# Another order in the context stage: exponentials one image ahead, two groups scaled before the first eviction, the context copied two images back

## The chip, the cores and the metric

The kernel runs on one core of one Trainium2 chip. The core has five engines that run side by side and meet only through semaphores and DMA: TensorE (PE, with its weight loads shown apart as PEld), VectorE (DVE), ScalarE (ACT), GpSimd (POOL) and SyncE (SP, which here only issues DMAs). The metric is the device time of the whole program in microseconds (us).

## What is computed

One block of a vision transformer over 128 images of 196 tokens, hidden size 192, 12 heads of 16: patch embedding, layer norm, attention with fake quantization, a residual with batch normalization, and a feed-forward part with experts for six tokens. The change touches one stage of the attention alone, the product of attention and values. The lines of the reference around it:

```python
def fake_quant(x, bits=8):
    qmax = float(2 ** (bits - 1) - 1)
    scale = jnp.maximum(jnp.max(jnp.abs(x)), 1e-08) / qmax
    return jnp.clip(jnp.round(x / scale), -qmax, qmax) * scale
...
scores = fake_quant(jnp.einsum('bhqd,bhkd->bhqk', q, k) / jnp.sqrt(jnp.float32(Dh)))
attn = fake_quant(jax.nn.softmax(scores, -1))
ctx = jnp.einsum('bhqk,bhkd->bhqd', attn, v)
ctx = ctx.transpose(0, 2, 1, 3).reshape(B, S, D)
ctx = fake_quant(ctx)
```

A scale of `fake_quant` needs the largest value over all 128 images, so each stage runs over all images, leaves its result in memory outside the core, and the next stage begins when the scale is known.

## The kernel before

`phase_context` runs over the 128 images (`b`). An image's scores, as 8-bit integers, are 19 tiles of 128 rows by 196 (`T = 19`), handled in three groups of 8, 8 and 3 tiles (`FIRST`, `TILES`; the group's number is `k`). For every image and group:

- **ACT, `exps(b, par, k)`** turns the integers `n` of a group into exponentials `ex`, one instruction for a group. `ex` has one buffer, so group k of an image may be written only when DVE and POOL have read group k of the image before.
- **DVE, `attend(b, par, k)`, and POOL,** scale the exponentials of a group tile by tile into 16-bit integers `at` (line 1079, one instruction for a tile). `POOLED` says how many tiles of each group POOL takes, the last ones; DVE takes the rest. POOL's factors come from `af_now`, which DVE copies for each image in `place_af`; POOL's first group of an image waits for it. POOL begins every group with a tiny operation (`c_idle`, line 1237).
- **PE, `turn(b, par, k)`,** transposes a group of `at` into one of two PSUM slots, which alternate from group to group. It waits for both scalers, and for the eviction that emptied the slot two groups before.
- **The evictions** bring the transposed groups to `atT` in SBUF: DVE's `evict(b, par, 0)` (two instructions, line 1271), `evict(b, par, 1)` (line 1275), `evict(b, par, 2)` (lines 1279 and 1282), and ACT's `evict(b, par)` (line 1132), which takes one bank of group 1.
- **PE, `context(b, par)`,** multiplies `atT` by the values `vi` (line 1206). ACT's `copy_context` (lines 1141, 1142) brings the product to `cx`, DVE's `search` (line 1290) finds its largest value, and SP stores it.
- **SP** loads `n` and `vi` of image b + 2 into the buffers of image b (two of each).

The order on every engine is written out by hand, in each block's `body(b, par, left)`, and `images` runs it (two images peeled at the start, a loop of two images a turn, two peeled at the end). For image b it is before:

- ACT: `exps(b, 2)`, `evict(b)`, `exps(b+1, 0)`, `copy_context(b-1)`, `exps(b+1, 1)`.
- DVE: `attend(b, 1)`, `evict(b, 0)`, `attend(b, 2)`, `place_af(b+1)`, `evict(b, 1)`, `attend(b+1, 0)`, `search(b-1)`, `evict(b, 2)`.
- PE: `turn(b, 0)`, `turn(b, 1)`, `context(b-1)`, `turn(b, 2)`.
- POOL: groups 0, 1, 2 of image b.

Of the kernel before, what the change touches and what calls it, by code (L numbers as in the profile page):

```python
# [1042 lines left out]
def phase_context(p):  # L1043
# [1 line left out]
    nc, d, B = p.nc, p.dram, p.B  # L1045
    T = 19
    FIRST, TILES = (0, 8, 16), (8, 8, 3)
    POOLED = (4, 4, 1)
    SHIFT = 128.0
    with ExitStack() as ctx:  # L1050
        def sb(name, shape, dt=F32):
# [15 lines left out]

        n_loaded, vi_loaded = parity_sems(p, "c_n_loaded"), parity_sems(p, "c_vi_loaded")
        cx_stored = parity_sems(p, "cx_stored")
        exp_ready, at_ready, at_turned = p.sem("c_exp_ready"), p.sem("at_ready"), p.sem("at_turned")  # L1070
        atT_by_act, atT_by_dve = p.sem("atT_by_act"), p.sem("atT_by_dve")
        at_by_pool, af_placed = p.sem("at_by_pool"), p.sem("af_placed")
        pick_ready, context_ready = p.sem("c_pick_ready"), p.sem("context_ready")
# [11 lines left out]
        with nc.Block() as block:  # L1085
            @block.sync
            def _(sp):
                clear_ended(p, sp)
                give(sp, *((s, 16) for s in cx_stored))

                def load_n(b, par):
                    sp.dma_start(n[:, par, :].bitcast(I32), row(d["n"], b)).then_inc(n_loaded[par], 16)

                def load_vi(b, par):
                    sp.dma_start(vi[:, par, :], row(d["vi"], b)).then_inc(vi_loaded[par], 16)

                for b in range(2):
                    load_n(b, b)
                    load_vi(b, b)

                def body(b, par, left):
                    if left >= 2:
                        sp.wait_ge(exp_ready, done(3 * b + 2))
                        load_n(b + 2, par)
                        sp.wait_ge(context_ready, done(b))
                        load_vi(b + 2, par)
                    sp.wait_ge(cx_copied, done(b))
                    sp.dma_start(row(d["ctx"], b), cx[:, par, :]).then_inc(cx_stored[par], 16)

                images(sp, B, body)  # L1110
                for s in cx_stored:
                    sp.wait_ge(s, 8 * B + 16)

            @block.scalar
            def _(act):
                give(act, (exp_ready, 2), (cx_copied, 2), (atT_by_act, 2))

                def exps(b, par, k):
                    u = 3 * b + k
                    if k == 0:  # L1120
                        act.wait_ge(n_loaded[par], landed(b, par))
                    if not is_first(b):
                        act.wait_ge(at_ready, u)
                        act.wait_ge(at_by_pool, u)
                    mine = slice(FIRST[k] * S, (FIRST[k] + TILES[k]) * S)
                    nc.scalar.activation(ex[:, mine], n[:, par, mine], ACT.Exp, scale=p.col("neg_s_unit")).then_inc(exp_ready, 1)  # L1126

                def evict(b, par):

# [15 lines left out]
                exps(0, 0, 1)  # L1145

                def body(b, par, left):
                    exps(b, par, 2)
                    evict(b, par)
                    if left:  # L1150
                        exps(b + 1, 1 - par, 0)
                    if not is_first(b):
                        copy_context(b - 1, 1 - par)
                    if left:
                        exps(b + 1, 1 - par, 1)

                images(act, B, body, lead=2)
                copy_context(B - 1, (B - 1) % 2)

            @block.tensor  # L1160
            def _(pe):
# [60 lines left out]
            def _(pool):  # L1222
# [4 lines left out]
                def body(b, par, left):  # L1227
                    for k in range(3):
                        u = 3 * b + k
                        pool.wait_ge(exp_ready, done(u))  # L1230
# [16 lines left out]
            def _(dve):  # L1247
# [6 lines left out]

                def attend(b, par, k):
                    u = 3 * b + k
                    dve.wait_ge(exp_ready, done(u))
# [41 lines left out]

                def body(b, par, left):  # L1300
                    attend(b, par, 1)
                    evict(b, par, 0)
                    attend(b, par, 2)
                    if left:
                        dve.wait_ge(at_by_pool, 3 * b + 2)
                        place_af(b + 1, 1 - par)
                    evict(b, par, 1)
                    if left:
                        attend(b + 1, 1 - par, 0)
                    if not is_first(b):  # L1310
                        search(b - 1, 1 - par)
                    evict(b, par, 2)

                images(dve, B, body, lead=2)
                search(B - 1, (B - 1) % 2)
# [888 lines left out]
```

## Time and profile before

| | us |
|---|---|
| median of 3 runs | 5277.63 |
| lowest and highest | 5274.87, 5278.62 |
| the profiled execution's own time | 5276.52 |
| its span | 5274.7 |
| context stage in it: first exponential starts | 2569.6 |
| last copy of a context starts | 3817.4 |

The profile is of one execution. Its time is 1.8 us more than its span, and 1.1 us under the median. Five engines stand in it with their busy time; the waits between them are inferred from semaphores. A timeline row that merges several instructions (x4) gives the start of the first and the time to the end of the last. On DVE and ACT the end of an instruction overlaps the start of the next by some tens of nanoseconds, so the distance of two starts, not the duration, is what an instruction takes from its engine.

### The profile page before, as it was taken

The numbers are of one execution on the slowest core, as the hardware profiler recorded it, in microseconds if no ns is written. First come the engines' busy times: TensorE is split into PE (matmuls) and PEld (weight loads), VectorE is DVE, ScalarE is ACT, GpSimd is POOL, SyncE is SP. The second block draws the span as 40 slices with busy tenths as digits, with TensorE's granted clock in tenths as the row PEclk, the third lists the DMA queues.
The fourth block names the chain that finished last, engine by engine and source line by source line (L and its number), as shares of the span: only waits on it lengthen the run. The fifth ranks groups of instructions, "written<-read, shape, count | busy, mean of one in ns | idle before, by whom it ended". The sixth has DMA issues, their size and how long they took to land. (4 is left out here: it accounts for less than half of the span.)

```text
span 5274.7 us, 102371 instructions
## 1 busy us (share of the span) xinstructions
PE 2785.6 (53%) x24731; PEld 2183.0 (41%) x24731; DVE 4104.0 (78%) x7705; ACT 3396.0 (64%) x8434; POOL 1597.8 (30%) x3464
## 2 busy tenths in 40 slices
PE   5888864444222222222355555555565006999998
PEld 5777751111000000000245454454443005888887
DVE  5666669999999999999766666666644997888883
ACT  4666655555699999999555555555466774655663
POOL 5655531111101000101255555555500002333330
PEclk9999985555555555555555555555555557999998
DMA  5776767777322222222233333333287773222221
GB/s 194 250 243 242 247 196 196 193 193 194 109 85 86 85 86 83 85 88 86 68 96 94 99 93 97 93 97 95 91 238 227 209 200 97 72 72 72 79 73 48
DMA packets 421242, 692.59 MB, mean 131 GB/s; under 512 B 41696, under 2 KB 265056, under 8 KB 414688
## 3 DMA queue, kind: packets, MB, share of 16 engines
q1 hardware_dynamic: 414128, 614.82, 39.6%
q10 hardware_dynamic: 7056, 77.07, 3.9%
q8 instruction: 27, 0.44, 0.0%
q14 instruction: 31, 0.25, 0.0%
HBM read 379.64 MB, written 312.08 MB: 131 GB/s over the span
## 5 line engine op out<-in xcount | busy, mean ns | idle before, releaser
L945 ACT ACTIVATE ex<-n_out,sc 128x196 f32<-128x196 uint8 x2432 | 1073.6, 443 | 109.6 <-DVE n_out L1005 109.6
L1174 PE MATMUL ps_at<-identb,at 128*98 128x128 bf16 x4608 | 575.9, 313 | 559.1 <-POOL at L1079 550.3
L1174 PEld LDWEIGHTS ps_at<-identb,at 128*98 128x98 bf16 x4608 | 497.6, 200 | 638.9 <-issue 628.5
L904 PE MATMUL ps_s<-qki_in 16*128 16x196 bf16 (+1 forms) x3072 | 199.6, 358 | 936.3 <-DVE n_out L1005 925.6
L1079 POOL TENSOR_SCALAR at<-c_ex,af_now 128x196 bf16<-128x196 f32 x1152 | 593.4, 527 | 0.0
L1079 DVE TENSOR_SCALAR at<-c_ex,rowsum 128x196 bf16<-128x196 f32 x1280 | 401.9, 370 | 245.5 <-ACT c_ex L1126 245.5
L1005 DVE SCALAR_TENSOR_TENSOR n_out<-ps_s,sc,max 128x1568 uint8<-128x1568 f32 (+1 forms) x384 | 562.2, 1505 | 21.2 <-DVE max L994 21.2
L986 DVE TENSOR_REDUCE rowmax<-ps_s 128x8 f32<-128x1568 f32 (+1 forms) x384 | 543.6, 1443 | 7.6 <-PE ps_s L904 5.3
L1126 ACT ACTIVATE c_ex<-n_in,sc 128x1568 f32<-128x1568 uint8 (+1 forms) x384 | 497.1, 1334 | 26.2 <-DMA n_in<-scratch_n 26.2
L904 PEld LDWEIGHTS ps_s<-qki_in 16*128 16x128 bf16 (+1 forms) x3072 | 67.1, 113 | 1068.8 <-DVE n_out L1005 1030.1
L1132 ACT ACTIVATE atT<-ps_at 98x1024 bf16<-98x1024 bf16 x128 | 131.1, 1024 | 568.8 <-PE ps_at L1174 568.8
L817 DVE TENSOR_REDUCE peaks<-ps_s 128x1568 f32 (+1 forms) x256 | 446.5, 1786 | 16.5 <-PE ps_s L741 0.7
L945 ACT ACTIVATION_READ_ACCUMULATOR ex<-n_out,sc (+1 forms) x2432 | 454.2, 187 | 0.0
L500 POOL TENSOR_TENSOR x_lo<-xp,x_hi 128x1024 fp32r<-128x1024 f32 x147 | 346.0, 2384 | 281.5 <-PE ps_h L336 157.7
L334 PE MATMUL ps_h<-whl,x_hi 128*128 128x384 f32 x1176 | 359.3, 369 | 109.5 <-POOL x_lo L500 99.5
L741 PE MATMUL ps_s<-qki_out 16*128 16x196 bf16 (+1 forms) x3072 | 218.6, 357 | 358.5 <-DVE qki_out L807 207.8
L1828 ACT ACTIVATE gT_hi<-ps_u,b 128x512 fp32r<-128x512 f32 x294 | 206.2, 701 | 307.6 <-PE ps_u L1758 289.2
L1770 PE MATMUL ps_o<-w2hl,gT_hi 128*128 128x384 f32 x1176 | 356.6, 369 | 9.7 <-DVE f_o L1914 9.7
L965 POOL TENSOR_TENSOR f_idle<-f_zero 1x1 f32<-1x1 f32 x128 | 23.5, 184 | 1022.9 <-DMA qki_in<-scratch_qki 1015.9
L336 PE MATMUL ps_h<-whl,x_lo 128*128 128x192 f32 x1176 | 297.6, 253 | 0.0
L711 ACT ACTIVATE qk<-qkf,sc 128x588 int16<-128x588 f32 x128 | 100.4, 784 | 302.3 <-DMA vf<-scratch_v 299.5
L1773 PE MATMUL ps_o<-w2hl,gT_lo 128*128 128x192 f32 x1176 | 294.1, 250 | 0.0
(260 smaller groups left out, 8167.7 us busy)
## 6 DMA issues: line engine op xcount, KB each, us to landing
xp<-in_x ACTq DMA_DIRECT2D x49, 1536.0 KB, 6.3
scratch_n<-n_out SPq DMA_DIRECT2D x128, 465.5 KB, 2.9
n_in<-scratch_n SPq DMA_DIRECT2D x128, 465.5 KB, 3.6
scratch_qk<-qk SPq DMA_DIRECT2D x49, 768.0 KB, 3.7
qkf<-scratch_qk SPq DMA_DIRECT2D x512, 73.5 KB, 2.9
scratch_qki<-qki_out SPq DMA_DIRECT2D x128, 294.0 KB, 2.7
qki_in<-scratch_qki SPq DMA_DIRECT2D x128, 294.0 KB, 2.8
scratch_ctx<-cx SPq DMA_DIRECT2D x128, 294.0 KB, 2.7
```

The costliest lines, as they stand in the source:

```text
L334: nc.tensor.matmul(ps_h[:, t % 2, 0:2 * D], x_hi[:, par, k, toks], whl[:, k].rearrange("p a e -> p (a e)"), start=(k == 0), stop=False)
L336: mm = nc.tensor.matmul(ps_h[:, t % 2, D:2 * D], x_lo[:, par, k, toks], whl[:, k, 0, :], start=False, stop=(k == KC - 1))
L500: ins = nc.gpsimd.tensor_tensor(x_lo[:, par, k:k + 2], xp[:, par, k:k + 2], x_hi[:, par, k:k + 2].bitcast(F32), ALU.subtract)
L817: nc.vector.tensor_reduce(peaks[:, k, bass.ds(b, 1)], ps[:, :, 0:2 * S], AX.XY, ALU.max, apply_absolute_value=True).then_inc(scores_read, 1)
L945: ins = nc.scalar.activation(ex[:, slot, c * S:(c + 1) * S], n[:, par, col * S:(col + 1) * S], ACT.Exp, scale=p.col("neg_s_unit"), accum_o ...
L986: nc.vector.tensor_reduce(rowmax[:, slot, 0:tiles(k)], scored(ps_s[:, slot], k).rearrange("p i (o s) -> p i o s", s=S), AX.X, ALU.max).the ...
L1005: nc.vector.scalar_tensor_tensor(out=n[:, par, 8 * k * S:(8 * k + w) * S].rearrange("p (i o s) -> p i o s", o=o, s=S), in0=scored(ps_s[:, ...
L1079: return eng.tensor_scalar(at[:, t, :], ex[:, t * S:(t + 1) * S], factor, SHIFT, ALU.mult, ALU.add)
L1126: nc.scalar.activation(ex[:, mine], n[:, par, mine], ACT.Exp, scale=p.col("neg_s_unit")).then_inc(exp_ready, 1)
L1174: return nc.tensor.transpose(turned(slot, bank)[:, to:to + 128], at[:, FIRST[k] + t, m * P:(m + 1) * P], p.identb[:])
L1770: nc.tensor.matmul(ps_o[:, t % 2, 0:2 * D], gT_hi[:, par, f, toks], w2hl[:, f].rearrange("p a e -> p (a e)"), start=(f == 0), stop=False)
L1773: mm = nc.tensor.matmul(ps_o[:, t % 2, D:2 * D], gT_lo[:, par, f, toks], w2hl[:, f, 0, :], start=False, stop=(f == FC - 1))
```

## The change

Only `phase_context` changes, and no instruction of the inner work is added or taken away but one: the numbers of tiles that POOL takes become (5, 4, 1), so DVE takes 3, 4 and 2. The rest is order and semaphores:

- ACT's order for image b becomes `exps(b+1, 0)`, `exps(b, 2)`, `exps(b+1, 1)`, `copy_context(b-2)`, `evict(b)`.
- DVE's order becomes `attend(b, 1)`, `attend(b, 2)`, `evict(b, 0)`, `place_af(b+1)`, `attend(b+1, 0)`, `evict(b, 1)`, `search(b-2)`, `evict(b, 2)`.
- The one semaphore that counted finished exponentials becomes three, one for each group.
- SP stores the context of image b - 2 and loads the values of image b + 1 in the body of image b.
- PE's and POOL's orders stay.

```diff
-    POOLED = (4, 4, 1)
+    POOLED = (5, 4, 1)
...
-        exp_ready, at_ready, at_turned = p.sem("c_exp_ready"), p.sem("at_ready"), p.sem("at_turned")
+        exp_ready = [p.sem(f"c_exp_ready{k}") for k in range(3)]
+        at_ready, at_turned = p.sem("at_ready"), p.sem("at_turned")
...
+                def store(b, par):
+                    sp.wait_ge(cx_copied, done(b))
+                    sp.dma_start(row(d["ctx"], b), cx[:, par, :]).then_inc(cx_stored[par], 16)
+
                 def body(b, par, left):
                     if left >= 2:
-                        sp.wait_ge(exp_ready, done(3 * b + 2))
+                        sp.wait_ge(exp_ready[2], done(b))
                         load_n(b + 2, par)
-                        sp.wait_ge(context_ready, done(b))
-                        load_vi(b + 2, par)
-                    sp.wait_ge(cx_copied, done(b))
-                    sp.dma_start(row(d["ctx"], b), cx[:, par, :]).then_inc(cx_stored[par], 16)
-
-                images(sp, B, body)
+                    if not isinstance(b, int) or b >= 2:
+                        store(b - 2, par)
+                    if left and not is_first(b):
+                        sp.wait_ge(context_ready, done(b - 1))
+                        load_vi(b + 1, 1 - par)
...
                 def body(b, par, left):
-                    exps(b, par, 2)
-                    evict(b, par)
                     if left:
                         exps(b + 1, 1 - par, 0)
-                    if not is_first(b):
-                        copy_context(b - 1, 1 - par)
+                    exps(b, par, 2)
                     if left:
                         exps(b + 1, 1 - par, 1)
+                    if not isinstance(b, int) or b >= 2:
+                        copy_context(b - 2, par)
+                    evict(b, par)
...
                 def body(b, par, left):
                     attend(b, par, 1)
+                    attend(b, par, 2)
                     evict(b, par, 0)
-                    attend(b, par, 2)
                     if left:
                         dve.wait_ge(at_by_pool, 3 * b + 2)
                         place_af(b + 1, 1 - par)
+                        attend(b + 1, 1 - par, 0)
                     evict(b, par, 1)
-                    if left:
-                        attend(b + 1, 1 - par, 0)
-                    if not is_first(b):
-                        search(b - 1, 1 - par)
+                    if not isinstance(b, int) or b >= 2:
+                        search(b - 2, par)
                     evict(b, par, 2)
```

After the last image, ACT copies and DVE searches the contexts of the last two images, where it was one.

On ACT, in the second image of the loop's turn, these are the rows before. `c_ex` is the exponentials (128x1568 for groups 0 and 1, 128x588 for group 2), `atT` the eviction, `cx` the copied context.

```order
L1126 ACTIVATE c_ex<-n_in,sc 128x588
L1130 REGISTER_ALU
L1132 ACTIVATE atT<-ps_at 98x8x128
L1121 ISA
L1123 REGISTER_ALU
L1126 ACTIVATE c_ex<-n_in,sc 128x1568
L1138 REGISTER_ALU
L1141 COPY cx<-ps_c 128x392
L1142 COPY cx<-ps_c 128x196
L1123 REGISTER_ALU
L1126 ACTIVATE c_ex<-n_in,sc 128x1568
```

And these now:

```order
L1129 ISA
L1131 REGISTER_ALU
L1134 ACTIVATE c_ex<-n_in,sc 128x1568
L1131 REGISTER_ALU
L1134 ACTIVATE c_ex<-n_in,sc 128x588
L1131 REGISTER_ALU
L1134 ACTIVATE c_ex<-n_in,sc 128x1568
L1149 COPY cx<-ps_c 128x392
L1150 COPY cx<-ps_c 128x196
L1138 REGISTER_ALU
L1140 ACTIVATE atT<-ps_at 98x8x128
```

Group 0 of the next image now stands ahead of group 2 of this one, and the eviction, which stood ahead of the two large exponentials, stands last.

On DVE, in the peeled second image (b = 1), where several tiles are merged into a row, before (`at` is the scaled tiles, `af_now` the factors for POOL, `atT` the evictions, `c_top` the search):

```order
L1079 TENSOR_SCALAR at<-c_ex,rowsum 128x196 x4
L1271 TENSOR_SCALAR atT<-ps_at 98x8x128 x2
L1079 TENSOR_SCALAR at<-c_ex,rowsum 128x196 x2
L1294 COPY af_now<-rowsum 128x19
L1275 TENSOR_SCALAR atT<-ps_at 98x2x8x64
L1079 TENSOR_SCALAR at<-c_ex,rowsum 128x196 x4
L1290 TENSOR_REDUCE c_top<-cx 128x1
L1279 TENSOR_SCALAR atT<-ps_at 98x2x4x64
L1282 TENSOR_SCALAR atT<-ps_at 98x2x12x4
```

And now, where the search is left out since it begins with the third image:

```order
L1080 TENSOR_SCALAR at<-c_ex,rowsum 128x196 x6
L1280 TENSOR_SCALAR atT<-ps_at 98x8x128 x2
L1303 COPY af_now<-rowsum 128x19
L1080 TENSOR_SCALAR at<-c_ex,rowsum 128x196 x3
L1284 TENSOR_SCALAR atT<-ps_at 98x2x8x64
L1288 TENSOR_SCALAR atT<-ps_at 98x2x4x64
L1291 TENSOR_SCALAR atT<-ps_at 98x2x12x4
```

The two tiles of group 2 moved ahead of the first eviction, and the tiles of the next image's group 0, now three, moved ahead of the second eviction.

## Rows read from the trace of the kernel before

**Rows 1.** Busy time in two stretches: context stage, then embedding; us, engine (instructions).

```profile
core 0: us, PE busy (x) PEld busy (x) DVE busy (x) ACT busy (x) POOL busy (x), PEclk, DMA share, GB/s
3200.00:3400.00 200.00, 115.19 (x1275) 98.85 (x1273) 126.29 (x346) 110.55 (x126) 105.42 (x245) 0.54 0.31 95
...
132.00:264.00 132.00, 106.37 (x704) 99.21 (x704) 85.97 (x199) 87.18 (x145) 79.34 (x68) 1.00 0.72 250
```

**Rows 2.** Waits from 2600 to 3800: engine, line <- releaser: us, times, longest.

```profile
POOL c_idle L1237 <- ACT c_ex L1126: 556.1, 246, 4.5
ACT atT L1132 <- PE ps_at L1174: 545.8, 123, 4.6
PE ps_at L1174 <- POOL at L1079: 501.3, 246, 3.4
DVE at L1079 <- ACT c_ex L1126: 234.8, 124, 1.9
```

**Rows 3.** Timeline of one image: start us, us, engine line, xcount [idle before <-releaser].

```profile
3200.55 1.02 ACT L1132 ACTIVATE atT<-ps_at 98x1024 bf16<-98x1024 bf16 x1 [4.46 <-PE ps_at L1174]
3201.47 1.59 ACT L1126 ACTIVATE c_ex<-n_in,sc 128x1568 f32<-128x1568 uint8 x1
3202.96 0.48 ACT L1141 COPY cx<-ps_c 128x392 f32<-128x392 f32 x1
3203.09 1.71 DVE L1079 TENSOR_SCALAR at<-c_ex,rowsum 128x196 bf16<-128x196 f32 x4 [1.93 <-ACT c_ex L1126]
3203.22 0.24 POOL L1237 TENSOR_TENSOR c_idle<-c_zero 1x1 f32<-1x1 f32 x1 [4.42 <-ACT c_ex L1126]
3203.44 1.65 POOL L1079 TENSOR_SCALAR at<-c_ex,af_now 128x196 bf16<-128x196 f32 x4
3203.54 2.29 ACT L1126 ACTIVATE c_ex<-n_in,sc 128x1568 f32<-128x1568 uint8 x2
3205.55 2.45 POOL L1079 TENSOR_SCALAR at<-c_ex,af_now 128x196 bf16<-128x196 f32 x4
3205.89 1.00 DVE L1079 TENSOR_SCALAR at<-c_ex,rowsum 128x196 bf16<-128x196 f32 x4
3207.39 1.29 DVE L1271 TENSOR_SCALAR atT<-ps_at 98x1024 bf16<-98x1024 bf16 x2 [0.51 <-PE ps_at L1174]
3208.23 1.94 PE L1174 MATMUL ps_at<-identb,at 128*98 128x128 bf16 x16 [0.88 <-POOL at L1079]
3208.60 0.54 DVE L1079 TENSOR_SCALAR at<-c_ex,rowsum 128x196 bf16<-128x196 f32 x2
3209.06 0.17 DVE L1294 COPY af_now<-rowsum 128x19 f32 x1
3210.10 1.17 PE L1206 MATMUL ps_c<-atT,vi_in 98*32 98x196 bf16 x24
3210.21 1.02 ACT L1132 ACTIVATE atT<-ps_at 98x1024 bf16<-98x1024 bf16 x1 [4.38 <-PE ps_at L1174]
3211.20 0.66 PE L1174 MATMUL ps_at<-identb,at 128*98 128x128 bf16 x4
```

**Rows 4.** ACT's eviction over the stage: ns min/median/max, first and last start.

```profile
L1132 ACT ACTIVATE atT<-ps_at x128: 1024/1024/1025, 2578.9 to 3812.9; 98x1024 bf16<-98x1024 bf16 x128
```

**Rows 5.** Groups of instructions from 2600 to 3800, mean ns of one.

```profile
L1079 POOL TENSOR_SCALAR at<-c_ex,af_now 128x196 bf16<-128x196 f32 x1113 | 574.5, 528 | 0.0
...
L1126 ACT ACTIVATE c_ex<-n_in,sc 128x588 f32<-128x588 uint8 x124 | 97.9, 789 | 0.0
L1275 DVE TENSOR_SCALAR atT<-ps_at 98x1024 bf16<-98x1024 bf16 x123 | 85.1, 692 | 114.4 <-PE ps_at L1174 114.4
L1290 DVE TENSOR_REDUCE c_top<-cx 128x588 f32 x124 | 92.5, 746 | 0.0
L1279 DVE TENSOR_SCALAR atT<-ps_at 98x512 bf16<-98x512 bf16 x124 | 50.6, 408 | 0.0
L1282 DVE TENSOR_SCALAR atT<-ps_at 98x96 bf16<-98x96 f32 x124 | 29.9, 241 | 0.0
```

**Rows 6.** The scaling tiles of both engines: ns min/median/max.

```profile
L1079 DVE TENSOR_SCALAR at<-c_ex,rowsum x1280: 304/314/658, 2571.3 to 3811.5; 128x196 bf16<-128x196 f32 x183
L1079 POOL TENSOR_SCALAR at<-c_ex,af_now x1152: 418/424/1359, 2573.4 to 3811.8; 128x196 bf16<-128x196 f32 x192
```

**Rows 7.** The load of `n_in`: us from issue to landing.

```profile
DMA to landing us min/median/max: 3.2/3.6/5.6
```

More of the change, by code:

```diff
@@ L1099, in _ @@
                     load_vi(b, b)
+                def store(b, par):
+                    sp.wait_ge(cx_copied, done(b))
+                    sp.dma_start(row(d["ctx"], b), cx[:, par, :]).then_inc(cx_stored[par], 16)
                 def body(b, par, left):
                     if left >= 2:
-                        sp.wait_ge(exp_ready, done(3 * b + 2))
+                        sp.wait_ge(exp_ready[2], done(b))
                         load_n(b + 2, par)
-                        sp.wait_ge(context_ready, done(b))
-                        load_vi(b + 2, par)
-                    sp.wait_ge(cx_copied, done(b))
-                    sp.dma_start(row(d["ctx"], b), cx[:, par, :]).then_inc(cx_stored[par], 16)
-                images(sp, B, body)
+                    if not isinstance(b, int) or b >= 2:
[3 more added lines that the diff above has]
+                        load_vi(b + 1, 1 - par)
+                images(sp, B, body, lead=2)
+                for b in range(B - 2, B):
+                    store(b, b % 2)
                 for s in cx_stored:
@@ L1115, in _ @@
             def _(act):
-                give(act, (exp_ready, 2), (cx_copied, 2), (atT_by_act, 2))
+                give(act, *((s, 2) for s in exp_ready), (cx_copied, 2), (atT_by_act, 2))
                 def exps(b, par, k):
@@ L1125, in exps @@
                     mine = slice(FIRST[k] * S, (FIRST[k] + TILES[k]) * S)
-                    nc.scalar.activation(ex[:, mine], n[:, par, mine], ACT.Exp, scale=p.col("neg_s_unit")).then_inc(exp_ready, 1)
+                    nc.scalar.activation(ex[:, mine], n[:, par, mine], ACT.Exp, scale=p.col("neg_s_unit")).then_inc(exp_ready[k], 1)
                 def evict(b, par):
@@ L1147, in body @@
                 def body(b, par, left):
-                    exps(b, par, 2)
-                    evict(b, par)
                     if left:
                         exps(b + 1, 1 - par, 0)
-                    if not is_first(b):
-                        copy_context(b - 1, 1 - par)
+                    exps(b, par, 2)
                     if left:
                         exps(b + 1, 1 - par, 1)
+                    if not isinstance(b, int) or b >= 2:
+                        copy_context(b - 2, par)
+                    evict(b, par)
                 images(act, B, body, lead=2)
-                copy_context(B - 1, (B - 1) % 2)
+                for b in range(B - 2, B):
+                    copy_context(b, b % 2)
             @block.tensor
@@ L1229, in body @@
                         u = 3 * b + k
-                        pool.wait_ge(exp_ready, done(u))
+                        pool.wait_ge(exp_ready[k], done(b))
                         if not is_first(b):
@@ L1256, in attend @@
                     u = 3 * b + k
-                    dve.wait_ge(exp_ready, done(u))
+                    dve.wait_ge(exp_ready[k], done(b))
                     if not is_first(b):
@@ L1306, in body @@
                         place_af(b + 1, 1 - par)
+                        attend(b + 1, 1 - par, 0)
                     evict(b, par, 1)
-                    if left:
-                        attend(b + 1, 1 - par, 0)
-                    if not is_first(b):
-                        search(b - 1, 1 - par)
+                    if not isinstance(b, int) or b >= 2:
+                        search(b - 2, par)
                     evict(b, par, 2)
                 images(dve, B, body, lead=2)
-                search(B - 1, (B - 1) % 2)
+                for b in range(B - 2, B):
+                    search(b, b % 2)
                 dve.wait_ge(cx_searched, done(B - 1))
```

## The prediction

> **What bounds the kernel now.** I read the busy time by stretches first. In the context stage no engine is full: of 200 us PE has 115, DVE 126, ACT 111 and POOL 105 [rows 1]. So the stage is bound by a ring of waits, and the table of waits names its members: POOL waits for ACT's exponentials 556 us, ACT's eviction waits for PE's transposes 546 us, and PE waits for POOL's scaling 501 us, nearly the same sum three times [rows 2]. The timeline of one image shows the ring in order [rows 3]: ACT's eviction at 3200.55, the exponentials of group 0 at 3201.47, the copy of the context at 3202.96, the exponentials of group 1 at 3203.54 (about 1.6 us long), POOL's four tiles of group 1 from 3205.55 for 2.45 us, PE's 16 transposes from 3208.23 for 1.94 us, and the next eviction at 3210.21. That is 9.66 us for this image. Over the stage, ACT's eviction starts first at 2578.9 and last at 3812.9 [rows 4], so the mean is 1234.0 / 127 = 9.72 us an image. The reader is to see that ACT stands in this ring with everything it has: it cannot make the next exponentials before the eviction, and the eviction cannot start before POOL and PE have used the last ones.
>
> **What the change does to that ring.** ACT now makes groups 0 (next image), 2 (this one) and 1 (next one) ahead of the eviction. Exponentials of the next group 1 need only that POOL has scaled this one, so they run while PE transposes. The old ring is cut: it stretches over two images. What is left of it, from one image's placed factors to those two images later, is POOL's two groups, a transpose, ACT's eviction, a transpose and DVE's eviction, about 0.4 + 2.1 + 0.2 + 2.5 + 0.2 + 1.9 + 1.0 + 2.0 + 1.3 = 11.6 us for two images, 5.8 us each. So the saving is limited by what is late next.
>
> **What is late next.** I name the operations of one image b and count from the start of `place_af(b)` on DVE, start to start:
>
> 1. `place_af` takes 0.17 us [rows 3]. POOL's group 0 of b waits for it.
> 2. POOL's tiny first operation starts 0.16 us after its release (the exponentials end at 3201.47 + 1.59 = 3203.06, the operation starts at 3203.22), and the first tile 0.22 us later at 3203.44 [rows 3].
> 3. Five tiles in place of four: four take 1.65 us, undisturbed by DVE's four beside them [rows 3]; a fifth adds 0.41. Together 2.06 us.
> 4. ACT's group 0 of b + 1 had to wait for these tiles, since `ex` has one buffer: 0.03 us to start, and the next ACT instruction follows 1.50 us later (2.29 us for two [rows 3], less 0.79 for the smaller one [rows 5]).
> 5. Group 2 of b comes behind it on ACT: 0.79 us [rows 5].
> 6. DVE's two tiles of group 2 wait for it (0.03 us), and the next instruction starts 0.46 us later (3208.60 to 3209.06) [rows 3].
> 7. DVE's first eviction of b now stands behind those tiles: 1.21 us (3207.39 to 3208.60) [rows 3]. Behind it stands `place_af(b+1)`.
>
> The sum is 0.17 + 0.16 + 0.22 + 2.06 + 0.03 + 1.50 + 0.79 + 0.03 + 0.46 + 1.21 = 6.63 us an image. This is a closed ring and each step of it is an order in the code, so the stage cannot be quicker while these durations hold. It is a new wait: DVE's eviction used to wait for PE's transposes and now waits behind its own tiles for ACT. From the end of POOL's tiles, the way over PE is 0.24 + 1.94 + 0.04 = 2.22 us, the way over ACT and DVE's two tiles is 0.03 + 1.50 + 0.79 + 0.03 + 0.46 = 2.81 us. PE has 0.6 us to spare, and its clock, granted at 0.54 here (mostly 1.2 GHz) and at 1.00 in the embedding stage, where PE is busy 81% of the stretch [rows 1], may rise as the stage gets denser without moving the ring.
>
> **What is added to the ring by contention.** The two scalers disturb each other, and rows show two ways. Group 0: DVE started first, POOL's four tiles still took 1.65 us, and DVE's four 1.71 in place of 1.00. Group 1: POOL's first tile was under way when DVE asked, DVE's four took 1.00 and POOL's four 2.45 [rows 3]. The longest tiles, 0.66 us on DVE and 1.36 on POOL [rows 6], are these waits. In the new order DVE's group 0 follows `place_af` at once, and POOL's starts 0.16 us behind: the first way, so step 3 stays. DVE's group 1 falls on POOL's group 1 and stretches that to 2.45 us; it ends about 0.17 + 0.16 + 0.22 + 2.06 + 0.2 + 2.45 = 5.3 us. Step 6 begins at 0.17 + 0.16 + 0.22 + 2.06 + 0.03 + 1.50 + 0.79 + 0.03 = 4.96 us, and so meets a POOL tile. It costs between nothing and one POOL tile, 0.42 us; I take half, 0.21. That gives **6.84 us an image**, with ends of 6.63 and 7.05.
>
> The Trainium skill, in "SBUF — State Buffer", section "Who interferes with whom", says that a DVE instruction in a two-port mode and a GpSimd instruction exclude one another for their whole length, and that `tensor_scalar` can be such an instruction. By that rule alone three DVE tiles and five POOL tiles would stand one after another, and step 3 would be longer; group 1 agrees (2.45 against 1.65 us), group 0 on POOL's side does not.
>
> **Whether another engine is full.** DVE, start to start: 0.17 for `place_af`, nine tiles at 0.25 undisturbed (1.00 for four) are 2.25, evictions 1.21 + 0.62 + 0.33 + 0.16, search 0.67 (each 0.07 to 0.08 less than its duration [rows 5]): 5.4 us, and with all tiles of groups 0 and 1 slowed to POOL's pace up to 1.2 more, 6.6. That is just under the ring. ACT: 1.50 + 0.79 + 1.50 + 0.58 + 0.92 = 5.3. PE: 1.94 + 1.94 + 1.10 + about 0.8 = 5.8. POOL: ten tiles of 0.41, three beginnings of 0.2 to 0.4 and 0.8 of stretch, about 5.8. The second eviction of DVE, the search and the third take 0.62 + 0.67 + 0.49 behind DVE's group 0 (1.3 at most), so DVE's group 1 starts some 3.25 us after `place_af`, after POOL's group 0 has ended (2.6). The copy two images back sits in ACT's slack. The load of `n` is nearer: it is issued when group 2 is done, lands 3.6 us later [rows 7] after some 0.2 us on SP, and group 0 of two images on needs it: 0.2 + 3.6 + 0.03 + 1.50 + 0.79 = 6.1 us, 0.7 under the ring. The three semaphores for one cost nothing: the waits they carry are for the same instructions. SP's store and value load have a whole image of slack.
>
> **The sum.** 9.72 - 6.84 = 2.88 us an image, by 127 is 366 us. The end of the stage gets one more copy and search behind the last eviction, and the start runs up as before: I take 3 us for both (copy 0.6, search 0.7, and the semaphores and DMA around them). So 5276.5 - 366 + 3 = 4913.5 for the profiled execution; the median lies 1.1 above it: **4914 us**.
>
> **The rivals.**
> - *DVE first at POOL's group 0.* If DVE's three tiles hold POOL up as they do in group 1, step 3 grows by 3 x 0.23 = 0.7: 7.54 us an image, 5276.5 - 2.18 x 127 + 3 = 5003 us. For it: DVE's tiles now come straight behind `place_af`, the same instruction that releases POOL, about 0.05 us earlier against POOL than before. Against it: the group 0 of before has the same offset and goes the other way. By the Trainium skill's rule above it would come out here too.
> - *The same, and DVE's group 1 falls into it.* POOL's group 0 then ends at 3.3 us, and DVE's four tiles, which can start from 2.65, go ahead of its last: 0.93 more less what POOL's group 1 no longer costs, about 8.3 us, 5276.5 - 1.42 x 127 + 3 = 5099 us.
> - *The load of n.* With 5.6 us to land, the longest of before [rows 7], in place of 3.6, its ring is 8.1 us: about 5075 us if it were every image. The denser stage has the DMA share at 0.31 x 9.7 / 6.84 = 0.44 [rows 1], while the embedding runs at 0.72, so I give it little.
> - *Quicker than the ring.* If an engine's steps are shorter than in these rows, DVE's own 5.4 to 6.6 us and the load's 6.1 are what remains; 6.2 us gives 4832.
> - *Slower than before.* POOL is held up at every tile of its group 0 and not once for a group: with five tiles at 1.36 us [rows 6], step 3 is 6.8 in place of 2.06 and the image 11.6 us, 5276.5 + 1.86 x 127 + 3 = 5516 us. It decides where a POOL tile of group 0 takes on average more than 0.41 + 2.88 / 5 = 0.99 us. Against it: POOL's nine tiles of an image average 0.528 us [rows 5] over a median of 0.424 [rows 6], which makes 9 x 0.104 = 0.94 us, one held tile an image.
>
> **How the numbers follow.** The ring as summed: 60% (4887 to 4940). DVE first at group 0: 22%. With group 1 as well: 6%. The load: 4%. Quicker: 4%. Slower than before: 3%, and 1% for a stage in which the ring stays as it was. The predicted time is the first case. The range of 4870 to 5040 us holds the first two with their spread and leaves out most of the others. Faster by over 0.2% (about 10 us, what a measurement of this kernel can tell from no change): 95%; within: 1%; slower: 4%.
>
> **What would show it.** In the profile after, the distance of ACT's evictions should be 6.6 to 7.05 us. DVE's two tiles of group 2 should wait for ACT's smaller exponential, ACT's group 0 for POOL's tiles, and POOL for `af_now`; ACT's eviction should hardly wait for PE. The first eviction of DVE should follow its own tiles without idle time. POOL's five tiles should take 2.06 us; 2.8 would mean the first rival. The prediction is wrong in its ring if DVE's first eviction still waits for PE, or if ACT's group 0 waits for a load.

## The result, and the profile after

| | before | after |
|---|---|---|
| median, us | 5276.38 (4 runs) | 4958.78 (4 runs) |
| lowest and highest | 5274.87, 5278.62 | 4957.65, 4960.16 |
| ratio | | 0.9398 (0.9382 to 0.9414) |
| span of the profiled execution | 5274.7 | 4958.0 |
| context stage, us an image | 9.72 | 7.22 |

The kernel is 318 us faster; 4914 was forecast, with a range of 4870 to 5040. The whole gain lies in the context stage. ACT's eviction, which answers to [rows 4], gives the pace of the images (ns min/median/max, then first and last start):

```profile
L1140 ACT ACTIVATE atT<-ps_at x128: 997/1030/1032, 2581.7 to 3499.3; 98x1024 bf16<-98x1024 bf16 x128
```

(3499.3 - 2581.7) / 127 = 7.225 us an image. 2.49 us less by 127 images is 317 us, all of the difference.

The waits of after, from 2600 to 3480 us, answer to [rows 2]:

```profile
PE ps_at L1183 <- POOL at L1080: 273.9, 157, 2.5
ACT c_ex L1134 <- POOL at L1080: 235.1, 122, 1.9
POOL c_idle L1246 <- DVE af_now L1303: 190.7, 122, 1.6
DVE at L1080 <- ACT c_ex L1134: 135.7, 122, 1.1
POOL c_idle L1246 <- ACT c_ex L1134: 99.1, 122, 0.8
```

The large waits of before are gone or changed: ACT's eviction doesn't wait for PE any more (546 us before), nor does DVE's first eviction. In their place stand three waits that come once an image (122 images): ACT for POOL, DVE for ACT's exponentials, POOL for `af_now`. These are the members of the ring that was forecast. (PE's wait for POOL is larger, but nothing in the ring waits for PE.) The timeline of one image shows them in order; it answers to [rows 3] (start us, us, engine, line, [idle before <-releaser]):

```profile
3204.19 0.16 DVE L1303 COPY af_now<-rowsum 128x19 f32 x1
3204.26 0.77 DVE L1080 TENSOR_SCALAR at<-c_ex,rowsum 128x196 bf16<-128x196 f32 x3
...
3204.52 0.33 POOL L1246 TENSOR_TENSOR c_idle<-c_zero 1x1 f32<-1x1 f32 x1 [1.56 <-DVE af_now L1303]
...
3204.83 2.12 POOL L1080 TENSOR_SCALAR at<-c_ex,af_now 128x196 bf16<-128x196 f32 x5
...
3206.72 1.72 DVE L1080 TENSOR_SCALAR at<-c_ex,rowsum 128x196 bf16<-128x196 f32 x4
...
3207.05 3.77 ACT L1134 ACTIVATE c_ex<-n_in,sc 128x1568 f32<-128x1568 uint8 x3 [1.93 <-POOL at L1080]
3207.09 1.64 POOL L1080 TENSOR_SCALAR at<-c_ex,af_now 128x196 bf16<-128x196 f32 x4
...
3209.55 0.74 DVE L1080 TENSOR_SCALAR at<-c_ex,rowsum 128x196 bf16<-128x196 f32 x2 [1.11 <-ACT c_ex L1134]
3209.71 0.47 POOL L1080 TENSOR_SCALAR at<-c_ex,af_now 128x196 bf16<-128x196 f32 x1
3210.21 1.27 DVE L1280 TENSOR_SCALAR atT<-ps_at 98x1024 bf16<-98x1024 bf16 x2
...
3211.40 0.16 DVE L1303 COPY af_now<-rowsum 128x19 f32 x1
...
3214.26 2.28 ACT L1134 ACTIVATE c_ex<-n_in,sc 128x1568 f32<-128x1568 uint8 x2 [1.93 <-POOL at L1080]
```

The reader is to follow the ring: the factors at 3204.19, POOL's five tiles to 3206.95, ACT's group 0 from 3207.05 and its group 2 behind it (the last row, of the next image, shows these two alone: 2.28 us), DVE's two tiles at 3209.55, the first eviction at 3210.21, the next factors at 3211.40. That is 7.21 us, and there is no slack in it.

A stretch of the stage, which answers to [rows 1]:

```profile
3000.00:3200.00 200.00, 134.69 (x1720) 119.34 (x1719) 169.59 (x446) 146.02 (x168) 133.93 (x361) 0.69 0.42 130
```

The columns are the length, the busy time of PE, PEld, DVE, ACT and POOL, the granted clock, and the DMA share and rate. DVE is now 85% busy. PE's granted clock rose from 0.54 to 0.69: it stands at its higher level, 2.4 GHz, in more of the stretch than before.

### The profile page after: what moved, and what is told of

Read it like the earlier page. It is cut to its first block and busy times, and to the rows that moved or that the text cites. A ratio compares the mean times of both kernels' runs of the same rounds, so it can differ in the third digit from the quotient of the medians.

```text
span 4958.0 us, 101799 instructions
## 1 busy us (share of the span) xinstructions
PE 2693.0 (54%) x24731; PEld 2119.8 (43%) x24731; DVE 4085.3 (82%) x7577; ACT 3396.7 (69%) x8434; POOL 1549.2 (31%) x3592
## 5 line engine op out<-in xcount | busy, mean ns | idle before, releaser
L1183 PE MATMUL ps_at<-identb,at 128*98 128x128 bf16 x4608 | 504.7, 294 | 338.5 <-POOL at L1080 327.3
L1134 ACT ACTIVATE c_ex<-n_in,sc 128x1568 f32<-128x1568 uint8 (+1 forms) x384 | 482.6, 1319 | 274.6 <-POOL at L1080 248.6
L1183 PEld LDWEIGHTS ps_at<-identb,at 128*98 128x98 bf16 x4608 | 451.3, 185 | 392.4 <-issue 387.0
L1080 POOL TENSOR_SCALAR at<-c_ex,af_now 128x196 bf16<-128x196 f32 x1280 | 542.1, 435 | 0.0
L741 PEld LDWEIGHTS ps_s<-qki_out 16*128 16x128 bf16 (+1 forms) x3072 | 72.8, 117 | 504.1 <-DVE peaks L817 401.7
```

Of the source, the lines that this page charges most:

```text
L1080: return eng.tensor_scalar(at[:, t, :], ex[:, t * S:(t + 1) * S], factor, SHIFT, ALU.mult, ALU.add)
L1183: return nc.tensor.transpose(turned(slot, bank)[:, to:to + 128], at[:, FIRST[k] + t, m * P:(m + 1) * P], p.identb[:])
```

## The experiments

All are the changed kernel with one thing different, unless said otherwise. The time an image is from the first and last start of ACT's eviction, as above. Two theories stood against each other at first. Theory A: the ring just shown sets the pace. Rival B: DVE is as good as full and sets it.

**One POOL tile less.** The ring's third step, by itself.

```diff
-    POOLED = (5, 4, 1)
+    POOLED = (4, 4, 1)
```

> The changed kernel with POOL's tiles back at (4, 4, 1); VectorE takes four tiles of group 0 again. Theory A: one POOL tile less in the ring, 0.41 us an image, 4959 - 52 = 4907 us. Rival B (VectorE is full): one more tile on VectorE, 0.23 to 0.41 us an image, 4988 to 5011 us.

Measured 4909.06 us (4907.83 to 4910.81), ratio to before 0.9306 (0.9291 to 0.9322), 6.80 us an image. Theory A gave 4907. DVE has one tile more and the stage is 50 us faster, which rules out B for the changed kernel. One part of the change, the fifth tile on POOL, is thus a loss.

**ScalarE's order of before.**

```diff
                 def body(b, par, left):
+                    exps(b, par, 2)
+                    evict(b, par)
                     if left:
                         exps(b + 1, 1 - par, 0)
-                    exps(b, par, 2)
-                    if left:
-                        exps(b + 1, 1 - par, 1)
                     if not isinstance(b, int) or b >= 2:
                         copy_context(b - 2, par)
-                    evict(b, par)
+                    if left:
+                        exps(b + 1, 1 - par, 1)
```

> The changed kernel with ScalarE's order of before (group 2, eviction, group 0 of the next, copy two images back, group 1 of the next); VectorE's new order and (5, 4, 1) stay. Theory A: the ring of before is closed again, 0.92 + 1.49 + 0.58 + 1.60 + 0.4 + 1.65 to 2.45 + 0.24 + 1.94 + 0.04 = 8.9 to 9.7 us an image, 5170 to 5277 us: all of the gain is in ScalarE's order. Rival C: VectorE's order brings some of it, under 5150 us.

Measured 5221.45 us (5220.48 to 5222.4), 0.9898 (0.9882 to 0.9915), 9.27 us an image. Its waits, from 2600 to 3700 us, are those of [rows 2] again:

```profile
POOL c_idle L1246 <- ACT c_ex L1134: 546.8, 119, 4.7
...
PE ps_at L1183 <- POOL at L1080: 483.6, 119, 4.4
ACT atT L1140 <- PE ps_at L1183: 474.8, 119, 4.7
```

So ACT waits for PE, PE for POOL and POOL for ACT again, and going back in ScalarE's order alone gives back 263 of the 318 us. The members are not all those of before, though: PE waits for POOL once an image (119 times), where it was twice (246 in [rows 2]). The timeline shows it:

```profile
3205.49 2.04 POOL L1080 TENSOR_SCALAR at<-c_ex,af_now 128x196 bf16<-128x196 f32 x5
...
3207.86 3.85 PE L1183 MATMUL ps_at<-identb,at 128*98 128x128 bf16 x32 [4.43 <-POOL at L1080]
...
3211.83 1.02 ACT L1140 ACTIVATE atT<-ps_at 98x1024 bf16<-98x1024 bf16 x1 [4.05 <-PE ps_at L1183]
```

The ring goes over POOL's group 0 (five tiles) and both groups of transposes in one run. Theory A had summed the way over POOL's group 1; its interval held the result by another path.

**VectorE's order of before.**

```diff
                     attend(b, par, 1)
-                    attend(b, par, 2)
                     evict(b, par, 0)
+                    attend(b, par, 2)
                     if left:
                         dve.wait_ge(at_by_pool, 3 * b + 2)
                         place_af(b + 1, 1 - par)
-                        attend(b + 1, 1 - par, 0)
                     evict(b, par, 1)
+                    if left:
+                        attend(b + 1, 1 - par, 0)
```

> The changed kernel with VectorE's order of before (first eviction ahead of the two tiles of group 2, group 0 of the next image behind the second eviction); ScalarE's order, the copies two images back and (5, 4, 1) stay. Theory A: the ring loses the first eviction (place_af now follows the two tiles directly): 7.22 - 1.19 = 6.0 us; the chain second eviction, group 0, two transposes is 0.62 + 1.3 + 0.24 + 3.9 + 0.04 = 6.1 us at PE's low clock, and VectorE needs 6.1 to 6.6. About 6.4 us an image, 4857 us (4825 to 4900): the new VectorE order costs rather than brings. Rival C (the groups scaled ahead of the eviction bring a good part of the gain): 5000 to 5276 us.

Measured 5009.88 us (5006.31 to 5014.98), 0.9499 (0.9483 to 0.9515), 7.60 us an image: slower than the changed kernel by 51 us, where 100 faster was expected. Theory A had said that the first eviction leaves the ring. It does not: it now waits for PE's transposes, and the two tiles and the factors still come behind it. From 2600 to 3450 us:

```profile
DVE atT L1280 <- PE ps_at L1183: 213.1, 112, 3.1
```

And the scalers disturb each other more. Two images of the timeline (first POOL, then DVE):

```profile
3205.80 0.18 POOL L1246 TENSOR_TENSOR c_idle<-c_zero 1x1 f32<-1x1 f32 x1 [0.21 <-DVE af_now L1303]
3205.97 3.86 POOL L1080 TENSOR_SCALAR at<-c_ex,af_now 128x196 bf16<-128x196 f32 x5
...
3214.24 1.16 POOL L1246 TENSOR_TENSOR c_idle<-c_zero 1x1 f32<-1x1 f32 x1 [1.24 <-DVE af_now L1303]
```

```profile
3206.05 0.69 DVE L1284 TENSOR_SCALAR atT<-ps_at 98x1024 bf16<-98x1024 bf16 x1 [0.42 <-PE ps_at L1183]
3206.66 0.78 DVE L1080 TENSOR_SCALAR at<-c_ex,rowsum 128x196 bf16<-128x196 f32 x3
...
3208.52 1.01 DVE L1080 TENSOR_SCALAR at<-c_ex,rowsum 128x196 bf16<-128x196 f32 x4
...
3213.97 0.69 DVE L1284 TENSOR_SCALAR atT<-ps_at 98x1024 bf16<-98x1024 bf16 x1
3214.57 0.78 DVE L1080 TENSOR_SCALAR at<-c_ex,rowsum 128x196 bf16<-128x196 f32 x3
```

In the first, POOL's group 0 takes 3.86 us in place of 2.12. It is under way when DVE's three tiles come at 3206.66 and again when its four come at 3208.52, and DVE goes ahead of it both times, each time with its whole group. In the second, POOL's tiny operation lies for 1.16 us, until DVE's second eviction and its three tiles are through. Of the 91 images between 2650 and 3350 us, 19 are of the first kind (over 3.5 us) and 61 of the second (1.1 to 1.2 us).

The mean image adds up so: from the factors to POOL's first tile 1.22 us (0.64 in the changed kernel), the five tiles 2.51 (2.12), from their end to the next factors 3.85 (4.45). The way over PE is 0.60 us shorter, the scaling on POOL 0.98 us longer; together 0.38 us more. In the changed kernel DVE's tiles of group 0 come right behind `place_af`, ahead of POOL's, and neither kind was seen there (96 images in the same stretch).

**The small exponential first.**

```diff
                 def body(b, par, left):
+                    exps(b, par, 2)
                     if left:
                         exps(b + 1, 1 - par, 0)
-                    exps(b, par, 2)
-                    if left:
                         exps(b + 1, 1 - par, 1)
```

> The changed kernel with one order on ScalarE turned round: group 2 of this image is made ahead of group 0 of the next one. Theory A (the ring place_af, POOL's group 0, ACT's group 0, ACT's group 2, VectorE's two tiles, VectorE's first eviction): VectorE's two tiles no longer wait for ACT (1.11 us an image in the profile after), the ring goes over PE in place of ACT: 0.33 + 0.31 + 2.12 + 0.24 + 1.94 + 0.04 + 1.19 = 6.17 us, and VectorE without its wait needs 7.22 - 1.11 = 6.1. So 6.2 us an image in place of 7.22, about 4959 - 1.0 x 127 = 4830 us (4815 to 4870). Rival B (VectorE is simply full, 85% busy, and the order of two exponentials doesn't matter): within 20 us of 4959.

Measured 4959.65 us (4953.88 to 4960.56), 0.9399 (0.9383 to 0.9414), 7.21 us an image: no change at all. Theory A missed by 130 us, yet its first part held: DVE's wait for ACT, 136 us of the stage in the profile after, is gone. The timeline tells where it went (DVE, then POOL):

```profile
3206.65 0.25 DVE L1290 TENSOR_SCALAR atT<-ps_at 98x96 bf16<-98x96 f32 x1
3206.90 3.27 DVE L1080 TENSOR_SCALAR at<-c_ex,rowsum 128x196 bf16<-128x196 f32 x6
3210.10 1.27 DVE L1279 TENSOR_SCALAR atT<-ps_at 98x1024 bf16<-98x1024 bf16 x2
```

```profile
3206.71 0.18 POOL L1245 TENSOR_TENSOR c_idle<-c_zero 1x1 f32<-1x1 f32 x1
3206.87 1.63 POOL L1080 TENSOR_SCALAR at<-c_ex,af_now 128x196 bf16<-128x196 f32 x4
```

DVE asks at 3206.90, POOL's first tile began at 3206.87. POOL's four tiles then run through undisturbed (1.63 us), and DVE's six take 3.27 us. The scaling tiles of the stage (ns min/median/max), of after and then of this run:

```profile
L1080 DVE TENSOR_SCALAR at<-c_ex,rowsum x936: 305/344/644, 2600.9 to 3349.0; 128x196 bf16<-128x196 f32 x188
```

```profile
L1080 DVE TENSOR_SCALAR at<-c_ex,rowsum x942: 302/309/2196, 2599.1 to 3348.8; 128x196 bf16<-128x196 f32 x189
```

One DVE tile lies up to 2.2 us. That led to theory D: who asks first decides how long each is held, and here the held tile ate what the shorter ring gave.

**Theory D's own test.** The last kernel again, with POOL's group 1 begun 0.17 us later, so that DVE asks first.

```diff
                         nc.gpsimd.tensor_tensor(idle[:, k:k + 1], zero[:], zero[:], ALU.add)
+                        if k == 1:
+                            nc.gpsimd.tensor_tensor(idle[:, 3:4], zero[:], zero[:], ALU.add)
```

> The kernel with group 2 ahead of group 0 on ScalarE (4960 us), and POOL begins its group 1 with two tiny operations in place of one, 0.17 us later. In its profile VectorE's first tile of group 1 asks 0.025 us after POOL's first tile and lies 2.03 us, through all four POOL tiles. Theory D (who asks first for the port that VectorE and POOL share decides, and the wait of a VectorE tile through a whole POOL group eats what the shorter ring gives): with VectorE first, its six tiles take 2.5 in place of 3.3 us, and the image 6.4 to 6.6 us, 4860 to 4880 us. Rival B (VectorE is full whatever the order): 4950 to 4980 us.

Measured 4857.32 us (4856.6 to 4860.5), 0.9209 (0.9194 to 0.9224), 6.44 us an image. An operation on one element, added to the program, took 102 us from it. DVE and POOL now:

```profile
3209.89 2.47 DVE L1080 TENSOR_SCALAR at<-c_ex,rowsum 128x196 bf16<-128x196 f32 x6
3212.32 1.29 DVE L1281 TENSOR_SCALAR atT<-ps_at 98x1024 bf16<-98x1024 bf16 x2
```

```profile
3210.22 0.18 POOL L1247 TENSOR_TENSOR c_idle<-c_zero 1x1 f32<-1x1 f32 x1
3210.39 1.79 POOL L1080 TENSOR_SCALAR at<-c_ex,af_now 128x196 bf16<-128x196 f32 x4
```

DVE's six tiles take 2.47 us, as expected, and POOL's four are hardly slower for it (1.79). Between 2600 and 3350 us 87 DVE tiles took over 1.5 us before, and 2 do now: the long hold is gone, and with it the loss. That the order of asking is the whole reason isn't shown by this; the last section comes back to it.

**The same operation where it should do nothing.** The edit of the last run on the changed kernel itself, with ScalarE's order kept; there DVE asks first anyway (3206.72 against 3207.09 in the timeline above).

> The changed kernel, ScalarE's order kept, with POOL's second tiny operation ahead of its group 1. In the profile after, VectorE's first tile of group 1 already asks 0.37 us before POOL's, and POOL's group 1 is not in the ring. Theory D (the operation helped only where it turned round who asks first): no change, 4949 to 4970 us. Rival: a later group 1 on POOL is worth something by itself, 4940 us or less.

Measured 4963.11 us (4960.71 to 4966.07), 0.9393 (0.9378 to 0.9409), 7.23 us an image: no change, as D says; the ring says it too, since POOL's group 1 is no member of it. This run and three below (the context twice, (3, 5, 2), and all together) shared a chip on which the kernel before took 5282.87 us, so the ratio compares them. These four are read for their times alone: that their output is right is not established, and no version to use is taken from them.

**Copy, search and store one image back.**

```diff
-                    if not isinstance(b, int) or b >= 2:
-                        copy_context(b - 2, par)
                     evict(b, par)
+                    if not is_first(b):
+                        copy_context(b - 1, 1 - par)
...
-                    if not isinstance(b, int) or b >= 2:
-                        search(b - 2, par)
+                    if not is_first(b):
+                        search(b - 1, 1 - par)
```

> The changed kernel with copy, search and store one image back again (the copy behind the eviction on ScalarE); both orders of exponentials and scaling stay. In the profile after, the copy ends about 0.8 us later this way and the third eviction of VectorE with it, but VectorE waits 1.1 us behind it anyway. Theory A (the ring of after): no change, 4949 to 4969 us. Rival: copying two images back carries part of the gain, over 5000 us.

Measured 4957.63 us (4956.13 to 4959.78), 0.9399 (0.9383 to 0.9415). The third part of the change is worth nothing here. The reason is not quite the one expected: DVE's wait of 1.1 us for ACT's exponentials is gone from this profile. DVE waits for the copy instead (from 2700 to 3300 us):

```profile
DVE c_top L1297 <- ACT cx L1149: 58.4, 83, 0.9
```

The rest of that wait goes into a held DVE tile (1.11 to 1.47 us in most images). Both fit into what DVE had to spare.

**The context twice.**

```diff
-                    for g in range(G):
+                    for g in [*range(G), *range(G)]:
```

> The changed kernel with the 24 matmuls of the context done twice, so PE has 0.7 to 1.1 us an image more to do. Theory A (PE is off the ring; in the profile after it has about 2.4 us of idle time an image, and the third transpose ends 1.3 us before VectorE evicts it): no change, 4949 to 4975 us. Rival E (PE is as near to the bound as ACT): 5000 us or more.

Measured 4964.62 us (4961.06 to 4965.68), 0.9396 (0.9381 to 0.9412), against 0.9398 for the changed kernel: no change with 24 more matmuls an image. The test is weaker than it was meant to be, though. From 2600 to 3350 us PE's busy time is 520.16 us in place of 510.05, only 0.1 us more an image where 0.7 to 1.1 was expected; the granted clock was 0.77 there in place of 0.68, and the mean transpose took 272 ns in place of 294. A second sign that PE is off the ring is in the profile after itself, in two images one behind the other:

```profile
3207.28 3.27 PE L1183 MATMUL ps_at<-identb,at 128*98 128x128 bf16 x32 [2.40 <-POOL at L1080]
...
3214.50 3.65 PE L1183 MATMUL ps_at<-identb,at 128*98 128x128 bf16 x32 [2.41 <-POOL at L1080]
```

The same work took 0.38 us more, and the factors still follow at 3204.19, 3211.40 and 3218.61, every 7.21 us.

**The factors ahead of the first eviction.**

```diff
                     attend(b, par, 2)
-                    evict(b, par, 0)
                     if left:
                         dve.wait_ge(at_by_pool, 3 * b + 2)
                         place_af(b + 1, 1 - par)
+                    evict(b, par, 0)
+                    if left:
                         attend(b + 1, 1 - par, 0)
```

> The changed kernel with place_af ahead of VectorE's first eviction. Theory A: the ring loses the first eviction, 1.19 us. Then POOL's group 0 begins beside that eviction and VectorE's three tiles fall into it; if they hold POOL it takes 2.8 in place of 2.12 us. So 6.03 to 6.7 us an image, about 6.5, 4868 us (4807 to 4918). Rival B (VectorE is as good as full, and what its waits lose its tiles gain in waiting for the port): within 30 us of 4959.

Measured 4906.97 us (4903.02 to 4908.25), 0.9302 (0.9287 to 0.9318), 6.82 us an image. It lies in theory A's interval, at its far end: of the 1.19 us that the ring lost, 0.41 came out. POOL shows where the rest went:

```profile
3207.49 0.18 POOL L1246 TENSOR_TENSOR c_idle<-c_zero 1x1 f32<-1x1 f32 x1 [0.37 <-DVE af_now L1303]
3207.66 3.05 POOL L1080 TENSOR_SCALAR at<-c_ex,af_now 128x196 bf16<-128x196 f32 x5
```

One POOL tile lies 1.43 us behind DVE's three tiles, so the five take 3.05 us in place of 2.12. The first tile starts 0.17 us behind the tiny operation in place of 0.31. So -1.19 + 0.93 - 0.14 = -0.40 us.

**Three tiles on POOL.** `POOLED = (3, 4, 1)`.

> The changed kernel with POOL's tiles at (3, 4, 1). With (5, 4, 1) it took 4959 us, with (4, 4, 1) 4909. The ring alone would give another 0.41 us an image, 4857 us. But VectorE's busy time, 169.6 of 200 us or 6.1 us an image after, grows by 0.23 a tile to 6.6, as long as the ring's 6.4, so I expect 4880 us (4857 to 4920). Rival B (VectorE was full from the start): slower than 4909.

Measured 4850.95 us (4847.94 to 4851.59), 0.9194 (0.9179 to 0.9209), 6.40 us an image. Each tile taken from POOL's group 0 gives its 0.41 us: 7.22, 6.80, 6.40. This is as far as this goes, since DVE is full now:

```profile
3000.00:3200.00 200.00, 150.52 (x1937) 129.35 (x1934) 199.06 (x565) 169.04 (x188) 125.33 (x344) 0.67 0.46 145
```

The time is 6 us under the expected interval: I had expected DVE to be full at 6.6 us. It does the work in 6.4, with a median tile of 0.311 us against 0.344 in the changed kernel.

**Group 2 shared, group 1 more on POOL.** `POOLED = (3, 5, 2)`.

> The changed kernel with POOL's tiles at (3, 5, 2), so VectorE takes nine as in the changed kernel, but one alone in group 2. Theory A: the ring is 7.22 - 0.82 for two POOL tiles less - 0.25 to 0.4 for one VectorE tile less = 6.0 to 6.2 us an image, VectorE's own time about 6.1 to 6.3 with waits for the port. About 6.2, 4829 us (4810 to 4855). Rival: VectorE's tiles gain in waits at the port what the ring loses, 4851 us as with (3, 4, 1), or more.

Measured 4810.35 us (4808.17 to 4810.68), 0.9105 (0.9089 to 0.912), 6.03 us an image, in the expected interval at its lower end. DVE is 98% busy (196.5 of 200 us), so ring and engine are nearly even.

**All together.** (3, 5, 2), the small exponential first, and the second tiny operation on POOL.

> POOL's tiles at (3, 5, 2), group 2 ahead of group 0 on ScalarE, and POOL's second tiny operation ahead of group 1. Theory A: the ring over ACT is gone, VectorE full at 6.1 us: 4815 us (4800 to 4840), unless the order at the port turns once more against VectorE (theory D: then up to 2 us in a held tile, 4860 us or more).

Measured 4862.07 us (4859.72 to 4867.37), 0.9207 (0.9192 to 0.9222), 6.44 us an image. Both outcomes had been named, and the bad one came: DVE is busy for 200.00 of 200 us, and its tiles take longer.

```profile
L1080 DVE TENSOR_SCALAR at<-c_ex,rowsum x1044: 302/483/1327, 2601.2 to 3348.2; 128x196 bf16<-128x196 f32 x174
```

The median tile takes 0.483 us where it took 0.317 in the run of theory D's own test. What set this off among the three edits wasn't separated. Two edits that were worth about 150 and 100 us, each in its place, are together worth less than the better one.

## Why the prediction came out as it did

**The old ring.** It was read rightly from the waits and the timeline, and it is cut. ScalarE's order of before brings 9.27 us an image back. It isn't the full 9.72, and the ring that comes back goes another way between POOL and PE: the kernel differs from the one before in VectorE's order and the fifth tile, and what each of them has in the 0.45 us isn't split.

**The new ring.** Its members and their order were forecast, and the profile after has each. That they set the pace is shown by making a step shorter (one POOL tile, -0.42 us; with the factors early, the steps that changed add up to the change), and by more work off the ring (PE's transposes 0.38 us longer in one image than in the next, the context twice, the copy one image back: no change).

**Its length was under-sized.** The sum was 6.63 us and, with contention, 6.84; the ends given were 6.63 and 7.05, and 7.22 lies outside them, as the median lies outside the first case's own 4887 to 4940 us. The stated range holds it only because it was drawn to take in the first rival too, DVE first at POOL's group 0 (5003 us), which did not come; that is luck and not the mechanism. Step by step, with the rows above against [rows 3, 5]:

| step | forecast | measured |
|---|---|---|
| factors to POOL's tiny operation | 0.33 | 0.33 |
| tiny operation to first tile | 0.22 | 0.31 |
| five tiles | 2.06 | 2.12 |
| to ACT's group 0 | 0.03 | 0.10 |
| groups 0 and 2 on ACT | 2.29 | 2.28 |
| to DVE's tiles | 0.03 | 0.22 |
| two tiles, start to start | 0.46 (and 0.21) | 0.66 |
| first eviction, start to start | 1.21 | 1.19 |
| sum | 6.63 (6.84) | 7.21 |

The terms that were too small stand between the large steps. For the hand-over to ACT and to DVE I took the shortest that I had seen, 0.03 us, though the same trace has others: POOL's tiny operation began at 3205.38 after ACT's exponential of 1.6 us from 3203.54, so 0.24 us later [rows 3]. They measured 0.10 and 0.22. The third term is no hand-over: POOL's tiny operation itself took 0.33 us in place of 0.24, beside DVE's three tiles, so the first tile came 0.31 us behind its start in place of 0.22. The three (0.07, 0.19 and 0.09) are 0.35 us of the missing 7.21 - 6.84 = 0.37, or 44 us of 45.

**Contention in step 6 had the right size and the wrong cause.** I took 0.21 us for DVE's two tiles meeting POOL's group 1. They cost 0.20 us, but POOL's group 1 was over by then (3207.09 + 1.64 = 3208.73). What they meet is POOL's group 2, which the same exponential releases: DVE's tile at 3209.55, POOL's at 3209.71. And POOL's group 1 took 1.64 us where I had said 2.45, as DVE asked before it and was the one held (1.72).

**Whether DVE holds POOL up in group 0.** Named as a rival with 22%; it didn't come (2.12 us). The reason given, that DVE starts first as before, held. But the price was real elsewhere: with the factors placed early DVE comes in the middle of POOL's group and holds it (3.05 us), and with VectorE's old order it does so in some images and holds the tiny operation in most.

**"Slower than before".** Against it I had an average, one held POOL tile an image. The run with VectorE's old order has images with a group held twice, for 1.74 us. It was not enough to make the kernel slower than before, but an average was a weak argument.

**DVE's own time.** Given as 5.4 to 6.6 us. With nine tiles, as in the sum, the runs with a full or nearly full DVE have 6.03 us ((3, 5, 2), 98% busy) and 6.44 (all together), both inside; (3, 4, 1) has 6.40 with eleven. But the small exponential first has 7.21 us with nine tiles and DVE 96% busy (192.16 of 200 us), above the range. The sum slowed the tiles to POOL's pace at most and had no term for a tile that lies through a whole POOL group.

## What to carry to other kernels

When a ring of waits is cut, write down the next one as a closed chain of starts and change one member on the chip to see whether it really is the bound; here one tile of 0.41 us more or less told more than the whole busy table. Where two engines disturb one another, ask for every group who comes first, and from which row that is known: 0.17 us on POOL decided 102 us of the whole. For the hand-over between engines take the middle of what the trace shows, not its smallest value; two such gaps were 0.26 of the 0.37 us missed. Of the kernels here, (3, 4, 1) in the changed kernel's order, 4851 us, is the one to go on with.

## What the runs showed that was not expected

The scaling tiles of DVE and POOL disturb one another in three ways:

- DVE comes to a POOL group that is under way, and DVE's whole group goes ahead: one POOL tile lies until it is through. POOL's group of four took 2.45 us in place of 1.65 before [rows 3], one of five 3.05 with the factors early, and 3.86 with two such meetings.
- The two take turns: POOL keeps its pace (1.64 us for four), DVE falls to POOL's (1.72 us for four). So it was where DVE had begun when POOL came.
- DVE lies until POOL's whole group is through, up to 2.2 us (the small exponential first). In about half of these images DVE asks 0.03 to 0.04 us behind POOL's first tile, in the others some hundredths ahead of it, but behind POOL's tiny operation; it lies as long in both.

Who asks first doesn't tell them apart in every case. With the factors early DVE's four tiles of group 1 ask 0.05 us behind POOL's first tile (3204.08 against 3204.03) and take turns with it, 1.70 us. And the run of all together has two outcomes for the same start. Both times DVE asks 1.11 us behind the first of POOL's five tiles:

```profile
3208.67 2.04 POOL L1080 TENSOR_SCALAR at<-c_ex,af_now 128x196 bf16<-128x196 f32 x5
3209.78 2.36 DVE L1080 TENSOR_SCALAR at<-c_ex,rowsum 128x196 bf16<-128x196 f32 x4
...
3253.57 2.25 POOL L1080 TENSOR_SCALAR at<-c_ex,af_now 128x196 bf16<-128x196 f32 x5
3254.68 1.89 DVE L1080 TENSOR_SCALAR at<-c_ex,rowsum 128x196 bf16<-128x196 f32 x4
```

In the first DVE's first tile lies for 1.32 us while POOL isn't slowed; in the second it takes 0.45 and the two take turns. What decides between the ways stays open. Shown is that one more tiny operation on POOL turned one into another.

The Trainium skill, in "SBUF — State Buffer", section "Who interferes with whom", says of a DVE instruction in a two-port mode and GpSimd that whoever issues first gets the shared pair of memory ports for its whole instruction and that the other fully blocks. The held tiles agree with the blocking, but in the first and third way a holder kept it over several instructions in a row (four DVE tiles of 0.25 us, four POOL tiles of 0.41), so a wait can be a group long, not an instruction. The turns do not agree: one after another, four DVE tiles and four POOL tiles would be 2.64 us, and in the profile after all eight are done from 3206.72 to 3208.73, in 2.01 us.

A tiny operation on POOL, 0.18 us long, was worth 102 us with one order of ScalarE and nothing with the other.
